# Two transformer layers on one core: 52 products of the identity in the openings of the attentions, and the projections' stores to DRAM on ScalarE's queue

## The chip, the core and the metric

The kernel runs on one core of one Trainium2 chip. Its engines are TensorE (PE in the profile), VectorE (DVE), ScalarE (ACT), GpSimd (POOL) and SyncE (SP), which here only issues DMAs. All run their own instruction streams and meet at semaphores. The metric is the device time of one execution in microseconds; several executions are timed and the median is told.

## What is computed

Input is x of 8 x 256 x 128 (float32), and x is changed six times in place:

```
x = x + 0.5 * L0_ffn(layernorm(x))      # 128 -> 64, per-channel 16-wide relu net, 64 -> 128
x = x + L0_attn(layernorm(x))           # 16 heads of 8, band of +0.1 near the diagonal, softmax
x = x + 0.5 * L0_ffn(layernorm(x))
x = x + 0.5 * L1_ffn(layernorm(x))      # FP4-quantised gate/up/down, 128 -> 352 -> 128
x = x + L1_attn(layernorm(x))           # 16 heads, low-rank q and k, causal softmax
x = x + 0.5 * L1_ffn(layernorm(x))
```

Each attention is `softmax(q k^T * scale + mask) v` over 256 rows, for 8 batches and 16 heads; the weights' products of L1 (`wq1`, `keffT`, `wk1`, `wv1` and so on) are made on the chip.

## The kernel before

All of x lies in SBUF as 16 tiles of 128 rows. The stages follow each other and each is a loop written out by hand with one step per group of tiles; every engine has its own order of work in the code, and there is no scheduler. Below, attention A is that of L0 and attention B that of L1.

**Projections** (`proj_phase`, four groups u = 0 to 3 of 512 columns). PE transposes the normalised tiles (L245), ACT copies them to `xT` (L251), PE makes q, k and v (L420, L424, L427). q and k are split into three bfloat16 parts, so that products of bfloat16 give float32 accuracy: ACT writes the first part (L435, `act_first`), DVE the rest `q_r`, `k_r` (L442, L444), ACT the second part (L449), POOL the third (L453). Then SP stores both to DRAM, six DMAs per group (`sp_save`, L462 and L464, 1 MB together). The body of step k does part of groups k, k-1 and k-2; SP's part of step k is the store of group k-2. `entrance` runs step 2, then `prefetch` on SP (it waits for the store of group 0, and then issues the 18 DMAs of `sp_stack`, L571 and L572, that load slots 0, 1 and 2 of `qst` and `kst` from DRAM with another layout), then steps 3, 4 and 5 interleaved with the two parts of the attention's opening (`front`). In projection A, steps 2 and 3 also end with three small products each of weights (L1456 on PE, their copies L1461 on ACT, counted by the semaphore `c_pc`).

**Attention.** It has 16 slots of 8 heads. A slot's work is in two passes. First the plain scores of its four pairs of heads (`pe_scores`, L597 and L598 in A, L600 to L604 in B, into PSUM banks 0 and 1 by turns), from which DVE takes row maxima (L733, L736, `dve_max`); a score for head h waits until the maximum of head h-2 is taken. The maxima go through POOL (`pool_split`), a transposing product on PE (`pe_maxT`, L669), ACT (`act_maxT`, L713) and a DMA (`sp_rows`, L583) into extra rows of `qst`. Then the shifted scores (`pe_shifted`, L617 to L628), which ACT turns into exponentials (L692), POOL masks, and PE multiplies by the values (`pe_values`, L643 to L649).

`front` does the first pass of slots 0 and 1 alone, 16 heads. `unit` n is the steady pattern: second pass of slot n with the first pass of slot n+2. Unit 0 has no previous slot, so it lacks a part of the values' products and the normalisation.

On SP the order around the opening is: store of group 0, 18 loads, stores of groups 1 and 2, `sp_rows` of slot 0, store of group 3, loads of slot 3.

## Time and profile before

| | us |
|---|---|
| median of 3 runs | 502.17 |
| the three runs | 497.94, 502.17, 507.01 |
| the profiled execution | 497.54 |
| its span, first to last instruction | 495.1 |
| PE busy | 414.6 (84%) |
| DVE busy | 349.8 (71%) |
| POOL busy | 302.4 (61%) |
| ACT busy | 284.3 (57%) |
| mean granted TensorE clock | 0.921 of full |

PE is busy as the profile counts it, with the ends of matmuls modelled, so the busy share also holds the latency of single products. Times in the trace are from the start of the span. The span is one execution; the outer time is 2.4 us longer. The granted clock is 1.00 at 2.4 GHz and 0.50 at 1.2 GHz.

### The profile page before, as it was taken

Reading aid. Unit: us, or ns where it says so; the run is one execution under the profiler, and the core shown is the slowest. Engines: PE = TensorE matmul, PEld = TensorE weight load, DVE = VectorE, ACT = ScalarE, POOL = GpSimd, SP = SyncE. Lnnn points to the kernel's source line nnn. Section 1 sums busy time; section 2 is a strip of 40 time slices with the busy share of each in tenths; the row PEclk is TensorE's granted clock in tenths of the full one; section 3 lists DMA queues with packets and bytes.
Section 4 is the critical chain, followed back from the end, with each engine's and each line's share of the span. In section 5 each row is a group of like instructions: output and inputs, shape, how many; then the busy total and the mean of one; then the engine's idle time right before and its main releaser. Section 6 shows DMA issues by size and latency. Waiting matters only on the chain.

```text
span 495.1 us, 11006 instructions
## 1 busy us (share of the span) xinstructions
PE 414.6 (84%) x3693; PEld 268.0 (54%) x3693; DVE 349.8 (71%) x876; ACT 284.3 (57%) x518; POOL 302.4 (61%) x575
## 2 busy tenths in 40 slices
PE   3997889999999985776879667789999999967965
PEld 1454425666666652344447445467777767535655
DVE  5768695887878851985699837765787887348982
ACT  5784605666666672647986324424557566677741
POOL 5324245777677773345899433535667677879961
PEclk9999956999999998989899859958999999989997
DMA  6000794322332100000000002694333332000001
GB/s 199 1 2 21 186 264 113 97 79 72 100 94 70 32 3 1 2 0 1 1 1 2 1 0 72 157 283 105 88 87 92 98 100 51 5 1 0 23 21 42
DMA packets 31122, 31.80 MB, mean 64 GB/s; under 512 B 4953, under 2 KB 26329, under 8 KB 31074
## 3 DMA queue, kind: packets, MB, share of 16 engines
q1 hardware_dynamic: 31074, 31.18, 23.5%
q8 instruction: 27, 0.44, 0.4%
q14 instruction: 21, 0.17, 0.1%
HBM read 21.30 MB, written 9.44 MB: 62 GB/s over the span
## 4 chain that ended last, share of the span: by engine, by line
PE 55%; POOL 13%; DVE 13%; issue 9%; ACT 6%; SPq 1%; DMA 1%; DVEq 0%; POOLq 0%; ACTq 0%
PE psum L643 6%; PE psum L297 4%; POOL hq L1353 4%; PE psum L597 3%; PE psum L627 3%; POOL hb_v L1348 3%; DVE nm L733 3%; PE psum L600 3%; PE psum L598 2%; PE psum L617 2%; PE psum L647 2%; DVE xn L232 2%; PE psum L618 2%; PE psum L420 2%; PE psum L285 2%
## 5 line engine op out<-in xcount | busy, mean ns | idle before, releaser
L692 ACT ACTIVATE h_sb<-psum 128x1024 f32<-128x1024 f32 (+1 forms) x128 | 110.7, 915 | 51.8 <-PE psum L618 26.9
L733 DVE TENSOR_REDUCE nm<-psum 128x2 f32<-128x512 f32 x128 | 82.2, 684 | 14.1 <-PE psum L598 12.8
L736 DVE TENSOR_REDUCE nm<-psum 128x3 f32<-128x384 f32 x128 | 65.5, 550 | 10.1 <-PE psum L604 9.0
L702 POOL TENSOR_TENSOR h_sb<-h_sb,bandw 128x512 f32<-128x512 f32 x48 | 61.0, 1271 | 0.0
L238 POOL TENSOR_TENSOR rstd<-veps,mhalf 128x4 f32<-128x4 f32 (+1 forms) x29 | 27.1, 934 | 44.6 <-DVE veps L224 43.8
L643 PE MATMUL psum<-h_sb,v_b 128*32 128x256 f32 x512 | 42.2, 402 | 4.6 <-POOL h_sb L702 4.1
L706 POOL TENSOR_SCALAR_AFFINE_SELECT h_sb<-h_sb 128x512 f32<-128x512 f32 x64 | 40.8, 637 | 0.0
L597 PE MATMUL psum<-kst,qst 72*128 72x256 bf16 x128 | 36.0, 299 | 3.5 <-DVE nm L733 2.7
L770 DVE RECIPROCAL rsum<-psum 128x16 f32<-128x16 f32 x32 | 8.2, 256 | 39.7 <-PE psum L659 39.7
L598 PE MATMUL psum<-kst,qst 72*128 72x256 bf16 x128 | 36.0, 298 | 0.0
L600 PE MATMUL psum<-kst,qst 72*128 72x128 bf16 x128 | 30.3, 236 | 6.5 <-DVE nm L736 5.3
L297 PE MATMUL psum<-h_sb,dw 128*64 128x256 f32 x256 | 33.2, 406 | 1.5 <-ACT h_sb L338 1.5
L601 PE MATMUL psum<-maskqk,identb 128*128 128x128 bf16 x128 | 29.9, 234 | 0.0
L604 PE MATMUL psum<-maskqk,identb 128*128 128x128 bf16 x128 | 29.8, 233 | 0.0
L602 PE MATMUL psum<-kst,qst 72*128 72x128 bf16 x128 | 29.8, 232 | 0.0
L603 PE MATMUL psum<-kst,qst 72*128 72x128 bf16 x128 | 29.5, 231 | 0.0
L338 ACT ACTIVATE h_sb<-s_sb,pk 128x512 f32<-128x512 f32 x40 | 29.1, 802 | 0.3
L245 PE MATMUL psum<-ident,xn 128*128 128x128 f32 x64 | 12.1, 320 | 19.7 <-DVE xn L232 14.5
L704 POOL TENSOR_TENSOR gate<-mhalf 128x1 f32<-128x1 f32 x64 | 12.4, 193 | 26.2 <-ACT h_sb L692 26.2
L1072 PE MATMUL psum<-wgT,fxT 128*128 128x352 f32 x64 | 24.6, 510 | 4.3 <-ACT fxT L1143 4.3
L718 ACT ACTIVATE ou<-psum 128x256 f32<-128x256 f32 x32 | 12.2, 383 | 27.4 <-PE psum L649 18.6
L297 PEld LDWEIGHTS psum<-h_sb,dw 128*64 128x64 f32 x256 | 17.8, 144 | 17.5 <-issue 7.4
(248 smaller groups left out, 1162.0 us busy)
## 6 DMA issues: line engine op xcount, KB each, us to landing
qst<-q_dram SPq DMA_DIRECT2D x96, 96.0 KB
kst<-k_dram SPq DMA_DIRECT2D x96, 96.0 KB
q_dram<-q_parts SPq DMA_DIRECT2D x16, 192.0 KB, 3.2
k_dram<-k_parts SPq DMA_DIRECT2D x16, 192.0 KB, 3.3
k_dram<-k_parts SPq DMA_DIRECT2D x16, 128.0 KB, 3.6
x<-in_L_attn_x SPq DMA_DIRECT2D x4, 256.0 KB, 4.4
out_x<-x SPq DMA_DIRECT2D x4, 256.0 KB, 2.3
pk<-in_packed SPq DMA_DIRECT2D x1, 689.5 KB, 5.8
```

Source lines behind the costliest of these rows:

```text
L297: last = nc.tensor.matmul(bank[2 + par][M * half:M * half + M, 0:256], dw2[:, p], h_sb[par][:, p, 256 * half:256 * half + 256], start=(p = ...
L597: nc.tensor.matmul(ps[:, 0:S], q[:, 0:P], k[:, 0:S], start=True, stop=True)
L598: last = nc.tensor.matmul(ps[:, S:2 * S], q[:, P:S], k[:, 0:S], start=True, stop=True)
L600: nc.tensor.matmul(ps[:, 0:P], q[:, 0:P], k[:, 0:P], start=True, stop=False)
L601: nc.tensor.matmul(ps[:, 0:P], identb[:], maskqk[:], start=False, stop=True)
L602: nc.tensor.matmul(ps[:, P:2 * P], q[:, P:S], k[:, 0:P], start=True, stop=True)
L643: nc.tensor.matmul(out[c], v[:, 0], pexp[2 * g + c // 2][:, c % 2, 0:S], start=(g == 0), stop=False)
L692: nc.scalar.activation(pexp[p][:, :, 0:w], psum[:, 4 + 2 * (p % 2):6 + 2 * (p % 2), 0:w], ACT.Exp, scale=scale).then_inc(sem("a_exp"), 1)
L702: ins = nc.gpsimd.tensor_tensor(wide, wide, bandw[:].unsqueeze(1).unsqueeze(1).to_broadcast([P, 2, 2, P]), ALU.mult)
L706: ins = nc.gpsimd.affine_select(out=diag, in_=diag, compare_op=ALU.is_ge, fill=0.0, base=0, pattern=[[0, 2], [0, 2], [1, P]], channel_mult ...
L733: nc.vector.tensor_reduce(nm[slot % 2][:, HEAD[h]], bank[e].rearrange("p (t k) -> p t k", t=2), AX.X, ALU.max, negate=True).then_inc(sem(" ...
L736: nc.vector.tensor_reduce(nm3[slot % 2][:, HEAD[h]], bank[e][:, 0:3 * P].rearrange("p (t k) -> p t k", t=3), AX.X, ALU.max, negate=True).t ...
```

## The change

Two things are changed.

1. `sp_save` becomes `act_save`: the six stores of each group are issued on ScalarE's own DMA queue, with the same waits (`p_qparts`, `p_kparts`), at the end of ACT's part of step k for group k-2. SP's body of the projection is gone. On ACT both parts of `front` now stand ahead of step 5, so that the copy for `sp_rows` of slot 0 comes ahead of the last store.
2. `pe_idle` issues products of the bfloat16 identity by four copies of itself (512 columns) into a PSUM bank that nobody reads. `pe_scores` calls it inside its loop over the two heads of a pair, so one stands behind each head's plain scores: 16 per attention in the two parts of `front`, and in unit 0 alone (`opening`) 8 more, and 2 among the shifted scores. That is 26 per attention, 52 in all. In `front` they write bank 6 (A) or bank 5 (B), and since bank 6 is also used by the weights' products, PE first waits until all six of these are copied (`c_pc`). In unit 0 they write bank 2.

```diff
-            def sp_save(sp, u, par):
+            def act_save(act, u, par):
...
-                    sp.dma_start(q_dram[inst, el].rearrange("a i d h t -> (a d h) i t"), parts[0][u % 4][:, e]).then_inc(sem(f"p_dram{u % 4}"), 16)
+                    nc.scalar.dma_start(q_dram[inst, el].rearrange("a i d h t -> (a d h) i t"), parts[0][u % 4][:, e]).then_inc(sem(f"p_dram{u % 4}"), 16)
...
                     act_first(act, k, par, 1, "k")
+                if there(2):
+                    act_save(act, k - 2, par)
                 for n in prepare.get(k - p0, []):
...
-            def sp_body(sp, k, par, there):
-                if there(2):
-                    sp_save(sp, k - 2, par)
...
+            def pe_idle(pe, n, b=6 if l0 else 5):
+
+                for _ in range(n):
+                    nc.tensor.matmul(bank[b], identb[:], identb[:].unsqueeze(1).to_broadcast([P, 4, P]), start=True, stop=True)
+
-            def pe_scores(pe, qd, slot, p):
+            def pe_scores(pe, qd, slot, p, idle=0, b=6 if l0 else 5):
...
                     last.then_inc(sem("a_s"), 1)
+                    pe_idle(pe, idle, b)
...
+                    opening = int(not has_prev)
                     if has_2:
-                        pe_scores(eng, *n2, 0)
+                        pe_scores(eng, *n2, 0, opening, 2)
                     pe_shifted(eng, qd, slot, 0)
+                    pe_idle(eng, opening, 2)
...
                 if which == "pe":
+                    if slot == 0:
+                        eng.wait_ge(sem("c_pc"), len(products) if l0 else len(products) + 3)
                     for p in range(PR):
-                        pe_scores(eng, q0, slot, p)
+                        pe_scores(eng, q0, slot, p, 1)
...
+                elif which == "act":
+                    at["front"](eng, which, 0)
+                    at["front"](eng, which, 1)
+                    run(ph, 5, 6)
```

How the instructions stand on ACT at the end of step 2 and the beginning of step 3 of projection A, before (`q_parts`, `k_parts` are the parts of q and k; `wq`, `wq1T`, `veff` the weights' products; the semaphores waited for are in brackets):

```order
L251 ACTIVATE xT<-psum 128x512 [waits p_vps,xT_ps]
L449 ACTIVATE k_parts<-k_r 128x2x256 [waits p_kr]
L435 ACTIVATE q_parts<-psum,bqs 128x2x256 [waits p_qps]
L435 ACTIVATE k_parts<-psum,pk 128x2x256 [waits p_kps]
L1461 ACTIVATE wq<-psum 128x128 [waits c_pe]
L1461 ACTIVATE wq1T<-psum 128x128 [waits c_pe]
L1461 ACTIVATE veff<-psum 64x128 [waits c_pe]
L449 ACTIVATE q_parts<-q_r 128x2x256 [waits p_qr]
L251 ACTIVATE xT<-psum 128x512 [waits p_vps,xT_ps]
```

The same place in the changed kernel:

```order
L435 ACTIVATE k_parts<-psum,pk 128x2x256 [waits p_kps]
L462 DMA q_dram<-q_parts 128x3x256 [waits p_kparts,p_qparts]
L464 DMA k_dram<-k_parts 128x3x256
L464 DMA k_dram<-k_parts 128x2x256
L462 DMA q_dram<-q_parts 128x3x256
L464 DMA k_dram<-k_parts 128x3x256
L464 DMA k_dram<-k_parts 128x2x256
L1470 ACTIVATE wq<-psum 128x128 [waits c_pe]
L1470 ACTIVATE wq1T<-psum 128x128 [waits c_pe]
L1470 ACTIVATE veff<-psum 64x128 [waits c_pe]
L449 ACTIVATE q_parts<-q_r 128x2x256 [waits p_qr]
L251 ACTIVATE xT<-psum 128x512 [waits p_vps,xT_ps]
```

The six stores of group 0 now stand between the first part of k of group 2 and all that ACT does for the weights and for group 3, whose `xT` comes last here; the same six stand again at the end of step 3, ahead of the copies of `keffT`, `wk` and `wv`. Projection B has the same order without the weights' products.

On PE at the end of projection A and the beginning of the opening, before (`keffT`, `veff` are weights' products, L597 and L598 the plain scores):

```order
L427 MATMUL psum<-pk,xT 128x128 x3
L1456 MATMUL psum<-wq1T,pk 64x128 [waits c_pc]
L1456 MATMUL psum<-keffT,pk 128x128 [waits c_pc]
L1456 MATMUL psum<-veff,pk 128x128 [waits c_pc]
L597 MATMUL psum<-kst,qst 128x256 [waits p_v,a_stack0,c_ba,c_masks]
L598 MATMUL psum<-kst,qst 128x256
```

The same place in the changed kernel:

```order
L427 MATMUL psum<-pk,xT 128x128 x3
L1465 MATMUL psum<-wq1T,pk 64x128 [waits c_pc]
L1465 MATMUL psum<-keffT,pk 128x128 [waits c_pc]
L1465 MATMUL psum<-veff,pk 128x128 [waits c_pc]
L600 MATMUL psum<-kst,qst 128x256 [waits c_pc,p_v,a_stack0,c_ba,c_masks]
L601 MATMUL psum<-kst,qst 128x256
L588 MATMUL psum<-identb 128x512
L600 MATMUL psum<-kst,qst 128x256
```

L588 is the added product, behind the two products of each head; the first score now waits for `c_pc` too.

## Rows read from the trace of the kernel before

**Rows 1.** Page, part 2: TensorE's granted clock in 40 slices of 12.4 us, in tenths

```profile
PEclk9999956999999998989899859958999999989997
```

**Rows 2.** Timeline, SP queue, projection A: start, us, engine, line, operation, names, count

```profile
47.75 0.40 SPq L462 DMA_DIRECT2D q_dram<-q_parts  x1
...
49.83 1.09 SPq L464 DMA_DIRECT2D k_dram<-k_parts  x2
...
52.87 0.35 SPq L571 DMA_DIRECT2D qst<-q_dram  x1
```

**Rows 3.** Timeline, end of projection A and its opening; in brackets idle and releaser

```profile
52.80 0.69 ACT L435 ACTIVATE k_parts<-psum,pk 128x512 bf16<-128x512 f32 x1 [0.17 <-PE psum L424]
...
54.33 0.28 ACT L1461 ACTIVATE wq<-psum 128x128 f32<-128x128 f32 x1 [0.84 <-PE psum L1456]
...
58.50 0.69 ACT L435 ACTIVATE k_parts<-psum,pk 128x512 bf16<-128x512 f32 x1 [0.17 <-PE psum L424]
...
59.75 0.27 ACT L1461 ACTIVATE keffT<-psum 64x128 f32<-64x128 f32 x1 [0.56 <-PE psum L1456]
...
60.72 0.28 PE L597 MATMUL psum<-kst,qst 72*128 72x256 bf16 x1
...
61.32 11.03 DVE L733 TENSOR_REDUCE nm<-psum 128x2 f32<-128x512 f32 x16
```

**Rows 4.** Timeline, PE: plain scores next to each other, at either clock

```profile
60.84 0.27 PE L598 MATMUL psum<-kst,qst 72*128 72x256 bf16 x1
...
79.42 0.42 PE L597 MATMUL psum<-kst,qst 72*128 72x256 bf16 x1
...
79.63 0.42 PE L598 MATMUL psum<-kst,qst 72*128 72x256 bf16 x1
```

**Rows 5.** Timeline, ACT: the first exponentials of units 0, 1 and 2 of A

```profile
73.90 1.94 ACT L692 ACTIVATE h_sb<-psum 128x1024 f32<-128x1024 f32 x2 [4.53 <-PE psum L618]
...
83.66 1.94 ACT L692 ACTIVATE h_sb<-psum 128x1024 f32<-128x1024 f32 x2 [2.97 <-PE psum L618]
...
90.64 1.94 ACT L692 ACTIVATE h_sb<-psum 128x1024 f32<-128x1024 f32 x2 [1.68 <-PE psum L618]
```

**Rows 6.** Windows: length, busy PE PEld DVE ACT POOL, then clock, DMA share, GB/s

```profile
62.00:63.00 1.00, 0.74 (x4) 0.24 (x4) 1.00 (x2) 0.14 (x1) 1.00 (x2) 0.72 1.12 252
...
66.00:67.00 1.00, 0.80 (x4) 0.26 (x4) 0.92 (x2) 0.00 (x0) 0.14 (x1) 0.50 1.12 329
...
82.00:83.00 1.00, 1.00 (x8) 0.54 (x5) 0.01 (x1) 0.00 (x0) 0.44 (x2) 0.54 0.79 172
```

**Rows 7.** Timeline, projection B and its opening

```profile
305.38 0.42 SPq L462 DMA_DIRECT2D q_dram<-q_parts  x1
...
310.42 0.60 ACT L435 ACTIVATE k_parts<-psum 128x512 bf16<-128x512 f32 x1 [0.26 <-PE psum L424]
...
311.74 0.34 SPq L571 DMA_DIRECT2D qst<-q_dram  x1
...
317.11 0.22 PE L600 MATMUL psum<-kst,qst 72*128 72x128 bf16 x1 [0.92 <-DVE v_all L474]
...
318.02 4.35 DVE L736 TENSOR_REDUCE nm<-psum 128x3 f32<-128x384 f32 x8
```

**Rows 8.** Timeline, B: the rows' DMA of slot 0 and who waits for it

```profile
324.98 0.27 ACT L713 ACTIVATE nmT<-psum 48x128 bf16<-48x128 f32 x1 [6.21 <-PE psum L669]
...
326.56 0.78 SPq L583 DMA_DIRECT2D qst<-nmT  x1
...
329.57 0.39 PE L627 MATMUL psum<-qst,kst 75*128 75x256 bf16 x1 [0.65 <-DMA qst<-nmT]
```

**Rows 9.** Timeline, ACT: the first exponentials of units 0, 1 and 2 of B

```profile
330.42 1.51 ACT L692 ACTIVATE h_sb<-psum 128x768 f32<-128x768 f32 x2 [3.87 <-PE psum L628]
...
339.27 1.51 ACT L692 ACTIVATE h_sb<-psum 128x768 f32<-128x768 f32 x2 [3.28 <-PE psum L628]
...
345.81 1.51 ACT L692 ACTIVATE h_sb<-psum 128x768 f32<-128x768 f32 x2 [1.44 <-PE psum L628]
```

More of the change, by code:

```diff
@@ L454, in pool_third @@
                                         ALU.subtract).then_inc(sem(f"p_{tag}parts"), 1)
-            def sp_save(sp, u, par):
-                sp.wait_ge(sem("p_qparts"), u + 1)
-                sp.wait_ge(sem("p_kparts"), u + 1)
+            def act_save(act, u, par):
+                act.wait_ge(sem("p_qparts"), u + 1)
+                act.wait_ge(sem("p_kparts"), u + 1)
                 for e in range(2):
                     el = bass.ds(2 * (u - p0) + e, 1)
-                    sp.dma_start(q_dram[inst, el].rearrange("a i d h t -> (a d h) i t"), parts[0][u % 4][:, e]).then_inc(sem(f"p_dram{u % 4}"), 16)
+                    nc.scalar.dma_start(q_dram[inst, el].rearrange("a i d h t -> (a d h) i t"), parts[0][u % 4][:, e]).then_inc(sem(f"p_dram{u % 4}"), 16)
                     for lo, hi in ((0, NPART), (NPART, NCYC)):
-                        sp.dma_start(k_dram[inst, el, lo:hi].rearrange("a j d h t -> (a d h) j t"),
+                        nc.scalar.dma_start(k_dram[inst, el, lo:hi].rearrange("a j d h t -> (a d h) j t"),
                                      parts[1][u % 4][:, e, 0:hi - lo]).then_inc(sem(f"p_dram{u % 4}"), 16)
@@ L530, in ahead @@
                     ln_pool(eng, nu0, 0, 4)
-            def sp_body(sp, k, par, there):
-                if there(2):
-                    sp_save(sp, k - 2, par)
-            return dict(pe=pe_body, act=act_body, dve=dve_body, pool=pool_body, sp=sp_body, first=p0, n=4, entry=entry, ahead=ahead)
+            return dict(pe=pe_body, act=act_body, dve=dve_body, pool=pool_body, first=p0, n=4, entry=entry, ahead=ahead)
         PR = HH // 2
@@ L827, in unit @@
                     if has_2:
-                        pe_scores(eng, *n2, 1)
+                        pe_scores(eng, *n2, 1, opening, 2)
                     if has_prev and l0:
@@ L831, in unit @@
                     if has_2:
-                        pe_scores(eng, *n2, 2)
+                        pe_scores(eng, *n2, 2, opening, 2)
                     if has_prev and not l0:
@@ L837, in unit @@
                     pe_shifted(eng, qd, slot, 2)
+                    pe_idle(eng, opening, 2)
                     pe_shifted(eng, qd, slot, 3)
@@ L843, in unit @@
                     if has_2:
-                        pe_scores(eng, *n2, 3)
+                        pe_scores(eng, *n2, 3, opening, 2)
                     pe_values(eng, qd, slot, 0)
```

## The prediction, made before the changed kernel ran

> **What bounds the kernel now.** I read the granted clock by slices first, then the timeline around the two slices groups in which it is low and the change acts, and last the windows. The clock is at 1.2 GHz through slices 5 and 6 and through slice 26 into 27 [rows 1], which are the openings of attention A (about 62 to 83 us) and B (322 to 339 us). In the openings two things are to be seen.
>
> First, when an opening starts. In A the first plain score runs at 60.72 us, 0.97 us behind the start of the copy of `keffT` on ACT (59.75), and DVE's row maxima begin at 61.32 [rows 3]. In B PE starts at 317.11 and DVE at 318.02 [rows 7]. So ACT's and PE's work at the projections' end sets the start. ACT has little slack there: between the first part of k of group 2 (52.80 + 0.69 = 53.49) and `wq` (54.33) it idles 0.84 us [rows 3].
>
> Second, what runs in it. DVE takes 16 maxima in 11.03 us, 0.69 each, without a gap [rows 3]: A's opening is bound by DVE, and the low clock costs it nothing. In B 8 maxima take 4.35 us, 0.54 each [rows 7]; 18 of them (16 of `front`, two of unit 0) would take 9.8 us, but PE's first shifted score comes at 329.57 [rows 8], 11.55 us after DVE's start. So B loses about 1.7 us there, 0.65 of it a wait for the rows' DMA. Unit 0 is then bound by PE: from its first exponentials to unit 1's it takes 9.76 us in A where the next unit takes 6.98 [rows 5], and 8.85 us in B where the next takes 6.54 [rows 9], although unit 0 has less work.
>
> **The stores on ACT.** SP issued the six stores of a group from 47.75 to 49.83 + 1.09 = 50.92, 3.2 us for six, and saw them landed at 52.87, 5.1 us after the first [rows 2]; in B the same took 305.38 to 311.74, 6.4 us [rows 7]. Nothing shows a DMA issued by ACT. Bounds: it costs ACT nothing (0), or what it costs SP (3.2 us for six). Both engines issue the same transfers by the same kind of instruction, so I take 3.2.
>
> *A.* The stores of group 0 stand behind ACT's k of group 2. They can be issued from 52.80 to 53.49 and end at 56.0 to 56.7, where `wq` ran at 54.33: 1.7 to 2.4 us late. The `xT` of group 3 is behind it, and with it PE's last projections, so ACT's last k moves from 58.50 to about 60.4. The stores of group 1 take ACT until 63.7, and only then comes `keffT` (59.75 before): 3.9 late. Behind it PE needs the same 0.97 us, and the new wait adds the copies of `wk` and `wv`, at most two of 0.27 us. The opening starts 4.3 us late (0 if issuing is free). The loads of slot 0 wait for the stores of group 0, now landed at 52.9 + 5.1 = 58.0; before they had from 52.87 to 60.72 and now have from 58.0 to 65.0, so they don't add.
>
> *B.* The stores of group 0 move from SP at 305.38 to ACT behind its k of group 2 at 310.42, 5 us later, and the 18 loads from 311.74 to 316.8 or later. Before, the loads of slot 0 had 5.4 us until PE started [rows 7]. Their six issues alone take 2.4 us (0.4 each by the spacing on SP), and then their data must land, now beside the stores of group 1. Bounds: 0 if they needed only 0.4 us of the 5.4, 5.9 with landing slowed by 0.8. I take 4.9 us. Here free issuing doesn't help much: the stores would still be 5 us late, 2.5 us of which I'd expect to remain.
>
> What SP gains: the rows' DMA of slot 0 in B was issued at 326.56 although ACT's copy ended at 325.25, since stores stood ahead of it on SP; PE waited 0.65 us for it [rows 8]. That goes: -0.65. The last stores now stand behind the copy for these rows on ACT and take 3.2 us, of the 4.53 us that ACT idles before the first exponentials in A [rows 5] and 3.87 in B [rows 9]; with that cover gone they would cost up to 3.2 us each. The stores of group 2 stand ahead of that copy, in ACT's idle time of 6.21 us [rows 8].
>
> **The products.** The trace has none of 512 columns in bfloat16. Scores of 256 columns follow each other in 0.12 us at 2.4 GHz (60.72, 60.84) and 0.21 at 1.2 (79.42, 79.63) [rows 3, 4]; so 0.22 to 0.24 and 0.42 us.
> At full clock, PE has per head in A 2 x 0.11 + 0.22 = 0.44 us of work against 0.69 on DVE, and in B 5 x 0.055 + 0.22 = 0.50 against 0.54. Both are hidden, in B barely. At half clock it is 0.85 in A (18 maxima would cost 2.9 us more) and 0.96 in B (18 would take 17.3 us, 5.8 more than the 11.55 of now).
> So all hangs on the clock. The hole comes first: PE's last projections end about when ACT copies their k (60.4 to 61.1 by the shift above), and the opening starts at 65.0: some 4 us with three small products in A, and by the same reckoning as much in B. The clock fell before with PE at 0.74 (62:63) [rows 6], so I expect 1.2 GHz at either opening's start. Behind it, PE at half clock stayed there with 0.80 busy as the page counts it, latency included (66:67), and rose at 82:83 at 1.00 [rows 6]. With the products PE at half clock has more work per head than DVE, thus no idle time, and I expect it back at 2.4 GHz some 5 us into the opening and from there to the end of unit 0, since products now fill the gaps.
> The sum: in A 5 us at 0.85 instead of 0.69 per head are 6 heads, +1.0. In B 5 us at 0.96 are 5 heads, the other 13 at 0.55 are 7.2 us: 12.2 against 11.55, +0.6. Unit 0 at full clock: 9.76 to 6.98 at best, -2.8, and ten products of 0.22 us in it, 2.2 us, mostly in the room left by the work that unit 0 lacks; I take -2.6. In B 8.85 to 6.54 at best, -2.3, I take -2.1. Bounds for unit 0 are from these to +4.2 - 0.6 = +3.6 each, if it stays at half clock with ten products of 0.42.
>
> A weighing by a page: the Trainium skill, "TensorE: Matmul & The Clock Gate", What's actually happening, says "the default state is throttled, and activity releases the throttle". By it even a low opening recovers under the added work, which this trace agrees with at 82.9 us, where the clock rose under full work. Without that rise the products would only be work at half clock, the third rival below.
>
> **Sum.** A: 4.3 + 1.0 - 2.6 = +2.7. B: 4.9 + 0.6 - 0.65 - 2.1 = +2.75. Together +5.5 us on the profiled execution's 497.54, 503.0 us. The median of the three runs is 4.6 us above that execution, and I carry the change over: 502.17 + 5.5 = 507.7, told as 507.5 us. All else is the same code, and all stages behind hang on the end of the stage before.
>
> **Rivals.**
> *ACT's issues are nearly free, or lie beside its other work.* For it: the ACT queue idles 0.84 us here and there [rows 3]. Then A starts on time, B 2.5 us late, and without A's hole the clock stays up there: A -2.8; B 2.5 - 1.05 (of the 1.7 in `front` what isn't the wait) - 0.65 - 2.1 = -1.3. Sum -4.1: 498, like the times below against the median.
> The Trainium skill, "DMA: Bandwidth & Descriptors", Issuing engines are not separate DMA queues, says that issuing from several engines saves only the sequencer's time, which is usually small beside the transfer. Here six issues took 3.2 us on SP, which is not small for an engine in the chain.
> *The delays are larger.* Loads and stores now meet on the DMA engines, which already show a share of 1.12 at 62:63 [rows 6]; the loads of slots 0 and 1 come 2 us later still in either attention, or the last stores run into the exponentials. +5.5 + 4.5: 512.
> *The clock stays at 1.2 GHz through the openings.* Then 9.2 of delay, 2.9 and 5.8 in `front` and 3.6 twice in the units less 0.65: +24.5: 527, much slower. Against it: the rise at 82.9 under like work. It decides from the point where the clock is not back by the end of `front`, which alone turns +5.5 into 5.5 + 1.9 + 5.2 = +12.6.
> *Faster by over 2%* needs 10 us: no delay at all in either, clock up all the time, which gives -2.8 - 1.7 - 2.3 = -6.8 (495), and 3 us more that I don't see. Both have a chance together in the numbers below.
>
> **How the numbers follow.** About 2% (10 us) is what a measurement of this kernel can tell from no change. Forecast 0.45 (its own range 503 to 512), free issues 0.20, larger delays 0.15, low clock 0.10, no delays and more 0.10. The range goes from 497.5 to 516: it leaves out the low clock and most of the last case. Faster by over 2% (below 492): half of the last case and a little of the free issues, 0.07. Slower by over 2% (above 512): the low clock, half of the larger delays, and some of the forecast, 0.25. Within: 0.68.
>
> **What will show it.** Right: six DMA issues on ACT's queue of about 0.5 us each between k of group 2 and `wq`; the opening of A starting 4 to 5 us behind the k of group 2 by comparison with before (60.72 - 52.80 = 7.9 us before, about 12.2 after), and of B (317.11 - 310.42 = 6.7 before, about 11.6 after) with PE waiting for `kst` or `qst`; the clock low for 3 to 7 us in each opening and then 1.00 up to unit 1; unit 0 of about 7 us. Wrong: issues of 0.1 us, or openings that start where they did; a clock at 0.50 in unit 0, or one that never falls; DVE's maxima spaced by more than 0.70 us in A at full clock; other stages longer than before.

## The result, and the profile of the changed kernel

| | before | changed |
|---|---|---|
| median, us (10 runs each) | 503.71 (495.99 to 508.89) | 505.30 (501.92 to 506.81) |
| profiled execution, us | 497.54 | 501.86 |
| its span, us | 495.1 | 499.7 |
| mean granted clock | 0.921 | 0.936 |

The ratio is 1.0117, 95% interval 1.0071 to 1.0162: slower, by less than the 2% that count as a change. It compares only undisturbed runs of the two kernels, and the medians hold slower ones of the kernel before, which is why it lies above the ratio of the two medians.

The page of the changed kernel first: the granted clock by slices of 12.5 us, the new DMA queue, the chain by engine, and one line of the issues.

```profile
PEclk9999879999999996889799958889999999989997
...
q10 hardware_dynamic: 17152, 8.39, 6.1%
...
PE 53%; POOL 13%; DVE 11%; issue 9%; ACT 7%; DMA 3%; ACTq 2%; SPq 0%; DVEq 0%; POOLq 0%
...
q_dram<-q_parts ACTq DMA_DIRECT2D x16, 192.0 KB, 3.5
```

8.39 MB have moved to a queue of their own (q10). ACT's queue now has 2% of the chain that ended last, where it had 0%, and DMA 3% where it had 1%. The low clock of the openings is shorter, not gone: counted from 0, slices 4 and 5 read 8 and 7, where 5 and 6 read 5 and 6 before [rows 1], and slices 24 to 27 read 8889 where they read 9958. By windows of 1 us the clock is low for about 7 us in each opening, and for about 3 us more at the end of each projection; before it was low for about 20 us in A and 17 in B. The mean clock is higher and the time is longer all the same.

**The opening of A.** Timeline of the changed kernel, all engines mixed, columns as in [rows 3]:

```profile
51.21 0.69 ACT L435 ACTIVATE k_parts<-psum,pk 128x512 bf16<-128x512 f32 x1 [0.17 <-PE psum L424]
51.27 0.43 ACTq L462 DMA_DIRECT2D q_dram<-q_parts  x1
...
53.38 1.11 ACTq L464 DMA_DIRECT2D k_dram<-k_parts  x2
54.53 0.28 ACT L1470 ACTIVATE wq<-psum 128x128 f32<-128x128 f32 x1 [2.64 <-issue]
...
54.86 0.43 PE L1465 MATMUL psum<-pk 128*64 128x128 f32 x2 [1.70 <-ACT wq L1470]
...
58.06 1.91 PE L424 MATMUL psum<-xT,pk 128*128 128x512 f32 x2
...
60.01 0.69 ACT L435 ACTIVATE k_parts<-psum,pk 128x512 bf16<-128x512 f32 x1 [1.02 <-PE psum L424]
60.07 0.42 ACTq L462 DMA_DIRECT2D q_dram<-q_parts  x1
...
61.72 0.92 ACTq L462 DMA_DIRECT2D q_dram<-q_parts  x1
61.79 0.93 SPq L570 DMA_DIRECT2D kst<-k_dram  x1
62.66 1.73 ACTq L464 DMA_DIRECT2D k_dram<-k_parts  x2
...
64.44 0.27 ACT L1470 ACTIVATE keffT<-psum 64x128 f32<-64x128 f32 x1 [3.75 <-issue]
...
66.56 0.37 PE L600 MATMUL psum<-kst,qst 72*128 72x256 bf16 x1 [0.57 <-ACT wv L1470]
...
67.18 0.69 DVE L737 TENSOR_REDUCE nm<-psum 128x2 f32<-128x512 f32 x1 [3.92 <-PE psum L601]
```

Read it from k of group 2 (51.21). The six stores of group 0 take ACT's queue from 51.27 to 54.49, 3.2 us, and `wq` starts 3.3 us behind k where it started 1.5 behind it before [rows 3]. PE waits 1.70 us for `wq`. The k product of group 3 then takes 1.91 us for its two halves, at the lower clock, where the same pair took 1.02 us at the higher one (the rows of `both_holes_filled` below show it). So ACT's k of group 3 comes 8.80 us behind k of group 2; before, 5.70. The second six stores meet SP's loads: an issue of 192 KB takes 0.92 us on ACT beside one of 0.93 us on SP, and all six take from 60.07 to 64.39, 4.3 us. ACT's other work idles 3.75 us ahead of `keffT`, which stands behind them. The first maximum comes 15.97 us behind k of group 2; before it was 8.52.

Three windows of the opening, columns as in [rows 6]:

```profile
66.00:67.00 1.00, 0.44 (x3) 0.35 (x4) 0.00 (x0) 0.98 (x3) 0.10 (x1) 0.50 0.83 275
68.00:69.00 1.00, 1.00 (x4) 0.43 (x4) 0.80 (x2) 0.00 (x0) 1.00 (x2) 0.50 0.74 201
72.00:73.00 1.00, 0.92 (x6) 0.40 (x6) 1.00 (x2) 0.00 (x0) 0.00 (x0) 1.00 1.04 284
```

The opening starts at 1.2 GHz and is back at 2.4 GHz by 72 us. The exponentials that answer to [rows 5]:

```profile
79.43 1.94 ACT L696 ACTIVATE h_sb<-psum 128x1024 f32<-128x1024 f32 x2 [3.92 <-PE psum L622]
...
86.78 1.94 ACT L696 ACTIVATE h_sb<-psum 128x1024 f32<-128x1024 f32 x2 [1.84 <-PE psum L622]
...
93.84 1.94 ACT L696 ACTIVATE h_sb<-psum 128x1024 f32<-128x1024 f32 x2 [1.68 <-PE psum L622]
```

Unit 0 takes 7.35 us (9.76 before), unit 1 takes 7.06 (6.98).

**The opening of B**, timeline, to be read beside [rows 7]:

```profile
314.55 0.60 ACT L435 ACTIVATE k_parts<-psum 128x512 bf16<-128x512 f32 x1 [0.26 <-PE psum L424]
314.61 0.39 ACTq L462 DMA_DIRECT2D q_dram<-q_parts  x1
...
319.74 0.31 SPq L569 DMA_DIRECT2D qst<-q_dram  x1
...
325.34 0.22 PE L603 MATMUL psum<-kst,qst 72*128 72x128 bf16 x1 [1.77 <-DMA kst<-k_dram]
...
325.90 1.02 DVE L740 TENSOR_REDUCE nm<-psum 128x3 f32<-128x384 f32 x2 [0.41 <-PE psum L607]
```

The loads of slot 0 begin 5.2 us behind k of group 2 (1.3 before) and PE ends waiting for them, 1.77 us for `kst`. The first maximum comes 11.35 us behind k of group 2 (7.60 before). What follows on ACT's queue and engine, with [rows 8, 9]:

```profile
333.91 0.27 ACT L717 ACTIVATE nmT<-psum 48x128 bf16<-48x128 f32 x1 [6.54 <-PE psum L673]
333.97 0.90 ACTq L462 DMA_DIRECT2D q_dram<-q_parts  x1
...
336.58 1.86 ACTq L464 DMA_DIRECT2D k_dram<-k_parts  x2
338.53 1.28 ACT L696 ACT_TABLE_LOAD   x1 [4.35 <-issue]
339.82 1.51 ACT L696 ACTIVATE h_sb<-psum 128x768 f32<-128x768 f32 x2
...
344.79 1.51 ACT L696 ACTIVATE h_sb<-psum 128x768 f32<-128x768 f32 x2 [1.85 <-PE psum L632]
...
351.33 1.51 ACT L696 ACTIVATE h_sb<-psum 128x768 f32<-128x768 f32 x2 [1.44 <-PE psum L632]
```

The last stores and the load of ACT's function table now stand one behind the other ahead of the first exponentials, with no idle time between the table load and them. These come 13.92 us behind the first maximum (12.40 before). Unit 0 then takes 4.97 us (8.85), and unit 1 takes 6.54, as before.

### The profile page after: what moved, and what is told of

It reads as the page before. It is cut to its first block, busy times and chain, and to the rows that moved or that the text cites. A ratio compares the mean times of both kernels' runs of the same rounds, so it can differ in the third digit from the quotient of the medians.

```text
span 499.7 us, 11111 instructions
## 1 busy us (share of the span) xinstructions
PE 417.2 (83%) x3745; PEld 269.7 (54%) x3745; DVE 348.6 (70%) x876; ACT 284.0 (57%) x518; POOL 302.2 (60%) x575
## 3 DMA queue, kind: packets, MB, share of 16 engines
q10 hardware_dynamic: 17152, 8.39, 6.1%
## 4 chain that ended last, share of the span: by engine, by line
PE 53%; POOL 13%; DVE 11%; issue 9%; ACT 7%; DMA 3%; ACTq 2%; SPq 0%; DVEq 0%; POOLq 0%
PE psum L647 6%; POOL hq L1362 4%; PE psum L600 3%; PE psum L631 3%; PE psum L297 3%; PE psum L603 3%; POOL hb_v L1357 2%; PE psum L621 2%; PE psum L651 2%; PE psum L601 2%; ACT h_sb L338 2%; DVE nm L737 2%; PE psum L420 2%; PE psum L622 2%; PE psum L588 2%
## 5 line engine op out<-in xcount | busy, mean ns | idle before, releaser
L600 PE MATMUL psum<-kst,qst 72*128 72x256 bf16 x128 | 34.0, 283 | 2.1 <-DVE nm L737 0.6
L603 PE MATMUL psum<-kst,qst 72*128 72x128 bf16 x128 | 29.2, 228 | 5.2 <-DVE nm L740 3.3
L601 PE MATMUL psum<-kst,qst 72*128 72x256 bf16 x128 | 33.5, 278 | 0.0
L297 PE MATMUL psum<-h_sb,dw 128*64 128x256 f32 x256 | 31.1, 385 | 1.2 <-ACT h_sb L338 1.1
L453 POOL TENSOR_TENSOR q_parts<-q_r,q_parts 128x512 bf16<-128x512 f32 x8 | 9.4, 1171 | 33.1 <-ACT q_parts L449 33.1
L604 PE MATMUL psum<-maskqk,identb 128*128 128x128 bf16 x128 | 28.5, 223 | 0.0
L607 PE MATMUL psum<-maskqk,identb 128*128 128x128 bf16 x128 | 28.4, 222 | 0.0
L605 PE MATMUL psum<-kst,qst 72*128 72x128 bf16 x128 | 28.4, 222 | 0.0
L606 PE MATMUL psum<-kst,qst 72*128 72x128 bf16 x128 | 28.1, 219 | 0.0
L245 PE MATMUL psum<-ident,xn 128*128 128x128 f32 x64 | 12.5, 328 | 17.9 <-DVE xn L232 12.7
L708 POOL TENSOR_TENSOR gate<-mhalf 128x1 f32<-128x1 f32 x64 | 12.4, 193 | 23.5 <-ACT h_sb L696 23.5
```

Source lines behind the costliest of these rows:

```text
L297: last = nc.tensor.matmul(bank[2 + par][M * half:M * half + M, 0:256], dw2[:, p], h_sb[par][:, p, 256 * half:256 * half + 256], start=(p = ...
L600: nc.tensor.matmul(ps[:, 0:S], q[:, 0:P], k[:, 0:S], start=True, stop=True)
L601: last = nc.tensor.matmul(ps[:, S:2 * S], q[:, P:S], k[:, 0:S], start=True, stop=True)
L603: nc.tensor.matmul(ps[:, 0:P], q[:, 0:P], k[:, 0:P], start=True, stop=False)
L604: nc.tensor.matmul(ps[:, 0:P], identb[:], maskqk[:], start=False, stop=True)
```

## Where the time went

I cut the span at rows that every kernel has. "A" and "B" run from ACT's first part of k of group 2 to the first exponentials of unit 2, so each holds an opening and units 0 and 1. "Between" runs from the exponentials of the last slot of attention A to the last write of `g_sb` in the feed-forward behind it.

| us | up to k of group 2 in A | A | between | B | rest | span |
|---|---|---|---|---|---|---|
| before | 52.8 | 37.8 | 46.7 | 35.4 | 322.4 | 495.1 |
| changed | 51.2 | 42.6 | 47.8 | 36.8 | 321.3 | 499.7 |
| difference | -1.6 | +4.8 | +1.1 | +1.4 | -1.1 | +4.6 |

Each column comes from one profiled execution per kernel, so it shows where the time went in that execution, with no interval. A and B together lost 6.2 us. The other stages run the same code. The 1.6 us ahead of A are not of the clock, which was 1.00 up to 57 us in either kernel, and stay unexplained; "between" goes with how long the clock is low in it, as told under experiments 5 to 7.

## The experiments

All eleven kernels compute the whole output. Their ratios are to the kernel before, run beside them on the same chip. The columns A, B and "between" are those of the table above, again from one execution each.

| kernel | ratio, 95% interval | A | B | between |
|---|---|---|---|---|
| the change | 1.0117 (1.0071 to 1.0162) | 42.6 | 36.8 | 47.8 |
| `stores_only` | 1.0205 (1.0141 to 1.0269) | 44.5 | 38.7 | 46.6 |
| `products_only` | 0.9942 (0.9903 to 0.9980) | 34.9 | 37.2 | 48.1 |
| `group0_on_sp` | 0.9988 (0.9963 to 1.0014) | 38.5 | 33.7 | 48.0 |
| `group2_on_act` | 0.9920 (0.9889 to 0.9951) | 36.2 | 32.0 | 48.2 |
| `loads_first` | 0.9869 (0.9804 to 0.9934) | 35.3 | 31.8 | 48.2 |
| `last_stores_on_sp` | 1.0241 (1.0169 to 1.0313) | 42.5 | 37.0 | 50.6 |
| `last_stores_behind_loads` | 1.0129 (1.0079 to 1.0178) | 41.3 | 35.9 | 46.7 |
| `front_products` | 1.0076 (1.0036 to 1.0116) | 38.2 | 36.5 | 48.3 |
| `half_products` | 1.0020 (0.9977 to 1.0062) | 39.7 | 31.4 | 48.2 |
| `hole_filled` | 1.0107 (1.0071 to 1.0142) | 40.9 | 36.7 | 49.0 |
| `both_holes_filled` | 1.0089 (1.0034 to 1.0144) | 40.0 | 36.0 | 46.6 |

### 1 and 2. One half of the change alone

My theory was that the stores on ACT cost more than the products give. Rival: the products cost time themselves. In `stores_only` the added products are gone, and with them the wait for `c_pc` ahead of the first score:

```diff
-                for _ in range(n):
+                for _ in range(0):
```

> The stores on ACT as in the change, none of the products and no wait for c_pc. Theory: A's opening starts 4.3 to 6 us late, B's 4 to 5, the last stores of B stand ahead of the table load and the first exponentials and cost up to 2 us, the rows' wait of 0.65 us goes; the clock is low in the openings as before. Sum +9.5 us, ratio 1.019 (1.014 to 1.024). Rival (ACT hides the stores, and the loss of the changed kernel is the products'): ratio 1.000 to 1.005.

Measured 1.0205: the stores alone cost about 10 us. A's first maximum comes 15.13 us behind k of group 2, and unit 0 takes 9.64 us, as it did before (9.76).

In `products_only` all stores go back to SP, in the order of before, and the 52 products stay:

```diff
-                if there(2):
-                    act_save(act, k - 2, par)
...
+            def sp_body(sp, k, par, there):
+                if there(2):
+                    sp_save(sp, k - 2, par)
```

> The 52 products and the wait for c_pc stay, the stores go back to SP as before. Theory (delays by the stores on ACT, cover by the products): with no hole ahead of the openings the products keep the clock at 1.00 from the opening's start; A gains 2.6 to 2.8 us in unit 0, B 1.0 in front and 2.1 in unit 0; the rows' DMA in B still waits behind stores on SP. Sum -5.5 us, ratio to before 0.989 (0.985 to 0.994); A's opening starts 0.5 us late at most by the new wait. Rival (the products are the loss: 52 of 0.22 to 0.42 us on PE's path, 11 us or more): ratio 1.01 or above. Rival (the clock doesn't follow the products): openings at 0.50 as before, ratio 1.00 to 1.02.

Measured 0.9942: a gain, half of what I expected. A gives its 2.9 us. B gives nothing (37.2 against 35.4). The timeline of PE, then of SP, and two windows of this kernel (all in B) say why:

```profile
333.30 0.23 PE L605 MATMUL psum<-kst,qst 72*128 72x128 bf16 x1 [1.74 <-DMA kst<-k_dram]
```

```profile
324.02 0.38 SPq L462 DMA_DIRECT2D q_dram<-q_parts  x1
...
326.08 1.08 SPq L464 DMA_DIRECT2D k_dram<-k_parts  x2
327.25 0.41 SPq L571 DMA_DIRECT2D qst<-q_dram  x1
```

```profile
332.00:333.00 1.00, 0.00 (x0) 0.00 (x0) 0.00 (x0) 0.00 (x0) 0.67 (x4) 1.00 0.78 179
334.00:335.00 1.00, 1.00 (x8) 0.81 (x7) 0.89 (x2) 0.24 (x1) 0.00 (x0) 0.50 0.79 160
```

Once unit 0 runs at full clock, unit 1's plain scores ask for the loads of slot 3 earlier than these come: SP issues them at 327.25, behind the stores of group 3 (324.02 to 327.16). PE stands idle for 1.74 us and the clock falls to 1.2 GHz behind it, for about 10 us. In the kernel before, SP issued these loads 13.6 us behind B's first maximum, later than here (11.9), and PE didn't wait for them. A faster unit 0 has run into a transfer that had been hidden. In A the same wait is 0.46 us, and the clock doesn't fall.

### 3 and 4. Which group's stores cost

`group0_on_sp` puts the stores of group 0 back on SP and leaves those of groups 1 to 3 on ACT. `group2_on_act` leaves only group 2 on ACT, and ACT's order there is again that of the kernel before.

```diff
-                if there(2):
+                if there(2) and k - 2 - p0 in (1, 2, 3):
```

> Products as in the change; the stores of group 0 by SP, at their old place, those of groups 1, 2 and 3 by ACT. It tells the late data (the loads of slot 0 wait for the stores of group 0) from ACT's time for issuing (group 1 ahead of keffT in A). Theory: in A the stores of group 1 still hold keffT back 3 to 4 us; in B the loads come in time and the opening starts as before, but the last stores ahead of the exponentials still cost up to 2 us. A +3.5 - 2.6 + 0.5, B -3 + 1.5: sum 0, ratio 1.000 (0.995 to 1.005). If it is the late data alone: ratio 0.990. If it is ACT's issuing in every group: ratio 1.006 or above.

```diff
-                if there(2):
+                if there(2) and k - 2 - p0 in (2,):
```

> Products as in the change; only the stores of group 2 are issued by ACT, those of groups 0, 1 and 3 by SP as before. Nothing of it stands ahead of an opening's start on ACT, and in B SP reaches the rows' DMA without the stores of group 2 ahead of it. Theory: -0.65 us against products_only by the rows' wait in B, so -6 us against before, ratio 0.988 (0.983 to 0.994). Rival (stores and loads meeting on two queues slow each other, wherever they are issued): slower than products_only by 2 us, ratio 0.993 or above.

The stores of group 0 on ACT cost 4.1 us in A (42.6 to 38.5) and 3.1 in B (36.8 to 33.7); those of groups 1 and 3 cost 2.3 and 1.7 more. With group 0 back on SP, B's first maximum comes 7.60 us behind k of group 2, exactly as before, so all of B's late opening is of these stores; in A it comes 11.36 us behind, where it was 15.97 in the changed kernel and 8.52 before. The stores of group 2 fall into ACT's idle time in the opening. B takes 32.0 us with them on ACT and 37.2 with them on SP: SP then reaches the loads of slot 3 sooner, and of PE's wait of 1.74 us for them 0.72 is left, behind which the clock stays up. A takes 1.3 us more than with all stores on SP (36.2 against 34.9), with about 3 us of low clock in its opening. The whole kernels can't be told apart by their ratios (0.9920 and 0.9942, the intervals overlap), so the gain of group 2 on ACT is shown for stretch B of one execution only.

### 5 to 7. The last stores and slot 3's loads

`loads_first` takes `group2_on_act` and puts SP's stores of group 3 behind the loads of slot 3:

```diff
+                if there(2) and k - 2 - p0 not in (2, 3):
+                    sp_save(sp, k - 2, par)
...
+                        if which == "sp" and slot == 1:
+                            saved(eng, 1)
...
+                    if not has_prev:
+                        store_last(eng)
```

> As group2_on_act, and on SP the loads of slot 3 stand ahead of the stores of group 3 instead of behind them, waiting for group 0's stores alone. In products_only PE waited 1.7 us for these loads in B's unit 0 and the clock then fell for 10.2 us. Theory (the products' gain is given back where loads of slot 3 come late): in A and B unit 0 ends without a wait for a load and the clock stays at 1.00 after it; 1 to 3 us under group2_on_act, ratio to before 0.988 (0.984 to 0.992). Rival (nothing of it was in group2_on_act, whose unit 0 took 7.42 us): same as group2_on_act, 0.992.

Measured 0.9869: it beats the kernel before and the changed one. That it also beats `group2_on_act` isn't shown, since the interval reaches to 0.9934 and holds the rival's 0.992. In the traces PE waited for slot 3's loads for 0.56 us in A and 0.72 in B with `group2_on_act`, and doesn't wait for them here; A takes 35.3 us for 36.2, B 31.8 for 32.0. The SP queue and ACT of this kernel in B, from two timelines:

```profile
324.00 0.76 SPq L599 DMA_DIRECT2D qst<-nmT  x1
324.81 0.45 SPq L587 DMA_DIRECT2D qst<-q_dram  x1
...
327.40 0.41 SPq L473 DMA_DIRECT2D q_dram<-q_parts  x1
```

```profile
323.99 1.28 ACT L714 ACT_TABLE_LOAD   x1
328.01 1.51 ACT L714 ACTIVATE h_sb<-psum 128x768 f32<-128x768 f32 x2 [2.73 <-PE psum L650]
...
334.83 1.51 ACT L714 ACTIVATE h_sb<-psum 128x768 f32<-128x768 f32 x2 [2.03 <-PE psum L650]
```

The loads of slot 3 are issued right behind the rows' DMA, and the stores follow at 327.40. The exponentials come 10.88 us behind the first maximum, and the table load lies in ACT's idle time.

`last_stores_on_sp` is the changed kernel with the stores of group 3 on SP, ahead of the loads of slot 3:

```diff
-                if there(2):
+                if there(2) and k - 2 - p0 in (0, 1, 2):
```

> The changed kernel with the stores of group 3 back on SP, behind the rows' DMA of slot 0; groups 0, 1, 2 stay on ACT. Theory (in B the last stores and then the table load, 4.4 + 1.3 us, stand ahead of the first exponentials and uncover about 2 us): in B the first exponentials come 10.5 to 12 us behind DVE's first maximum instead of 13.9; total 1 to 2 us under the changed kernel, ratio to before 1.008 (1.003 to 1.012). Rival (unit 0 catches up anyway, since its end hangs on PE and on slot 3's loads): as the changed kernel, 1.012.

It was slower still, 1.0241. In B this is a draw (37.0 against 36.8): the first exponentials come 11.68 us behind the first maximum instead of 13.92, and unit 0 takes 7.51 us instead of 4.97, with PE waiting 0.81 us for slot 3's loads. So the last stores on ACT cost less than I thought, since unit 0 catches up. About 3 us more appeared where nothing was changed, in the stretch "between". `last_stores_behind_loads` separates the two:

```diff
-                if there(2):
+                if there(2) and k - 2 - p0 in (0, 1, 2):
...
+                    if not has_prev:
+                        store_last(eng)
```

> The changed kernel, with the stores of group 3 alone back on SyncE's queue, and this time behind the loads of slot 3 instead of ahead of them; the loads of slot 3 wait only for the stores of group 0. Everything else (groups 0 to 2 on ScalarE, all 52 products) stays. Theory (slot 3's loads late behind the last stores end unit 0 of B, and the stores ahead of the exponentials on ScalarE cost as well): max to first exponentials in B 13.9 to about 12, unit 0 of B 5.0 as now or little more, so the stretch of B from k2 to unit 2 about 34 instead of 36.8, and unit 0 of A as in the changed kernel; ratio to the kernel before about 1.006. The stretch of the feed-forward behind A, which took 50.6 us with the last stores on SP and 47.8 in the changed kernel, is a second sample here: 47.8 if it has nothing to do with the place of these stores. Rival (the last stores on ScalarE cost nothing, since unit 0 catches up): B stays at 36.8, ratio 1.012.

B takes 35.9, between my 34 and the rival's 36.8. From the first maximum to unit 1's exponentials it takes 18.09 us (11.14 + 6.95) against 18.89 in the changed kernel: the last stores on ACT cost 0.8 us there, not 2.8. In A the same stretch is 19.99 against 19.60, so nothing. The ratio, 1.0129, can't be told from that of the change. "Between" took 46.7 us, so the 50.6 did not come from taking the last stores off ACT. In the traces it goes with the time for which the clock is low in it: 46.6 to 46.7 us where it is low for about 7 us (before, `stores_only`, this kernel and `both_holes_filled`), 47.8 to 48.3 where for about 17 (the change and the six others), and 49.0 (`hole_filled`) and 50.6 where for about 20. The last two differ by 1.6 us at the same length of low clock, so its length isn't the whole of it.

### 8 and 9. How many products, and how wide

`front_products` has `group2_on_act`'s stores and none of the ten products in unit 0 of either attention; `half_products` is `loads_first` with products of 256 columns:

```diff
-                    opening = int(not has_prev)
+                    opening = 0
```

> As group2_on_act, but the 20 products in the units 0 are left out; the 32 behind the heads of front stay. Theory (once at 2.4 GHz, unit 0's own work keeps the clock there): the unit has up to 2.2 us less on PE, yet lacks cover behind its waits; same within 0.5%, ratio 0.990 (0.985 to 0.997). Rival (the products of unit 0 are what holds the clock): clock at 0.50 in unit 0 in A or B, 2.5 us or more slower than group2_on_act, ratio 0.997 or above.

```diff
-                    nc.tensor.matmul(bank[b], identb[:], identb[:].unsqueeze(1).to_broadcast([P, 4, P]), start=True, stop=True)
+                    nc.tensor.matmul(bank[b][:, 0:2 * P], identb[:], identb[:].unsqueeze(1).to_broadcast([P, 2, P]), start=True, stop=True)
```

> The fastest kernel so far (all 52 products; stores of groups 0, 1 and 3 on SyncE, those of group 2 on ScalarE, the last ones behind slot 3's loads), with each added product 256 columns wide instead of 512. Theory: the products' use is that TensorE stays at 2.4 GHz through the openings and unit 0. If half the width still holds the clock, the openings stay at 34.9 to 35.3 us (A, k2 to unit 2) and 31.8 (B) and the ratio is about 0.987 to 0.990. If it doesn't, the granted clock goes to 0.50 for some us in either opening or unit 0, as without the products in unit 0, and the ratio is 0.997 or more.

Both lose the clock, in different places. Without the products in unit 0 it falls in unit 0 of A and in unit 1 of B, for about 10 us each: A's unit 0 takes 9.96 us and B's unit 1 takes 10.58, and the ratio goes from 0.9920 to 1.0076. In A it falls at 75 us, ahead of any wait for a load. In B it falls behind a wait of 2.66 us for slot 3's loads (0.72 in `group2_on_act`), since unit 0 without the products is sooner at them; so there the missing products and the late loads aren't separated. With half the width B is as fast as in `loads_first` (31.4 against 31.8), but A takes 4.4 us more. The clock there is low for about 20 us. Windows of `half_products` in A:

```profile
66.00:67.00 1.00, 1.00 (x6) 0.47 (x6) 1.00 (x2) 0.00 (x0) 0.91 (x2) 0.50 0.97 285
...
84.00:85.00 1.00, 1.00 (x12) 0.51 (x16) 0.50 (x1) 0.00 (x0) 0.35 (x2) 0.50 0.65 205
86.00:87.00 1.00, 1.00 (x12) 0.86 (x9) 0.95 (x2) 0.37 (x1) 0.00 (x0) 1.00 0.66 152
```

PE reads 1.00 busy in all three, and the clock is 0.50 in two of them, 18 us apart. In the changed kernel it came back within 5 us of the opening's start under products of 512 columns. So the products' width mattered here, and the busy share as the page counts it didn't tell whether the clock would come back.

### 10 and 11. Filling the holes ahead of the openings

`hole_filled` is the changed kernel with 13 more products in A, ahead of the weights' products that wait for `keffT`, and 8 in B, ahead of the first score. `both_holes_filled` adds 7 in A, where PE waits for `wq`:

```diff
+                    if n == 4:
+                        for _ in range(13):
+                            nc.tensor.matmul(bank[6], identb[:], identb[:].unsqueeze(1).to_broadcast([P, 4, P]), start=True, stop=True)
...
+                        if not l0:
+                            pe_idle(eng, 8)
```

> The changed kernel with 13 more products of the identity on PE in A, ahead of the product that waits for keffT's copy, and 8 more in B right ahead of the opening's first score. They fill the holes in which PE waits for ACT's stores and for the loads. Theory (the clock falls in these holes, and the openings' first heads pay for it): A's and B's openings start at 1.00 instead of 0.50; 5 heads at 0.69 instead of 0.85 and 4 at 0.55 instead of 0.96; 2 us under the changed kernel, ratio 1.008 (1.003 to 1.013). Rival (the delay alone is the loss and the first heads' clock is no part of it): the same as the changed kernel, 1.012, or slower by what the products add.

```diff
+                    if n == 2:
+                        pe.wait_ge(sem("p_qr"), 2)
+                        for _ in range(7):
+                            nc.tensor.matmul(bank[3], identb[:], identb[:].unsqueeze(1).to_broadcast([P, 4, P]), start=True, stop=True)
```

> The changed kernel with the products ahead of the openings that filled TensorE's last hole (13 in A, 8 in B), and 7 more in A, into bank 3, ahead of the weights' third product, where TensorE waits for the copies of the weights behind ScalarE's first six stores. Theory (the second projection group behind that wait ran at 1.2 GHz because of the wait): the projections of group 3 run at 2.4 GHz, ScalarE's k of group 3 comes about 1.5 us earlier than in the changed kernel (60.01 minus 51.21 = 8.8 us behind k2 now, about 7.3 then), the stretch of A 40.9 to about 39.5; ratio about 1.007. Rival (the second stores on ScalarE take the time back, or the low clock there hides behind the stores): A stays at 40.9 and the ratio at 1.011.

In `hole_filled` A's opening runs at full clock throughout. The first exponentials come 11.22 us behind the first maximum, 1.03 less than in the changed kernel; that is the price of its low start. In B the 8 products themselves hold up the first score, from 10.79 us behind k of group 2 to 11.43, and the stretch is the same (36.7 against 36.8). In `both_holes_filled` the projections of group 3 run at full clock too:

```profile
56.10 1.68 PE L488 MATMUL psum<-identb 128*128 128x512 bf16 x7
56.78 0.28 ACT L1479 ACTIVATE wq<-psum 128x128 f32<-128x128 f32 x1 [2.65 <-PE psum L1474]
...
57.71 0.43 PE L1474 MATMUL psum<-pk 128*64 128x128 f32 x2
...
60.46 1.02 PE L424 MATMUL psum<-xT,pk 128*128 128x512 f32 x2
```

The k product takes 1.02 us instead of 1.91. ACT's k of group 3 comes 8.07 us behind k of group 2, 0.7 sooner than in either of the others, of the 1.5 I expected, since the 7 products end later than `wq` is there and hold up the next product by about 0.6 us. A's first maximum comes 14.35 us behind k of group 2, where it took 15.30 in `hole_filled`. By the ratios (1.0107 and 1.0089) neither kernel can be told from the change; what the holes cost is read from A alone. A is 7.7 us longer in the changed kernel than with all stores on SP (42.6 against 34.9), and filling the holes gives back 2.6 of them. The holes are a smaller part of the loss than the issues on ACT that make them.

## Why the prediction was right, and where it was off

The forecast, +5.5 us and 507.5 us (a ratio of 1.011), was borne out by 1.0117; the profiled execution took 501.86 us for 503.0. The mechanism, stores on ACT that delay both openings against products that shorten the units 0, was borne out by experiments 1 to 4. That the total came so close is in part luck, as the terms show. Term by term, with the same rows on either side:

| term | predicted | in the profile |
|---|---|---|
| A, late opening | +4.3 | +7.45 (15.97 - 8.52) |
| A, first maximum to first exponentials | +1.0 | -0.33 (12.25 - 12.58) |
| A, unit 0 | -2.6 | -2.41 (7.35 - 9.76) |
| B, late opening | +4.9 | +3.75 (11.35 - 7.60) |
| B, first maximum to first exponentials | +0.6 - 0.65 | +1.52 (13.92 - 12.40) |
| B, unit 0 | -2.1 | -3.88 (4.97 - 8.85) |
| all the rest | 0 | -1.5 |

**Right.** An issue on ACT costs what it costs on SP: 3.2 us for six, 51.27 to 54.49. The stores of group 0 delay ACT's chain in A and the loads in B, and PE waits for `kst` there. The clock falls ahead of A's opening and early in B's, and comes back some 5 us into either. Heads at half clock in A are spaced 0.85 us, and unit 0 is at 7.35 us. The rival "ACT's issues are nearly free" falls by the six issues and by experiment 1. The rival "the clock stays at 1.2 GHz" was real as a danger: `half_products` shows it in A's opening and unit 0, and `front_products` in A's unit 0 and B's unit 1. The products as added were enough. One sign of being wrong that I had named did appear: a stage that nothing touched, "between", was 1.1 us longer.

**A's late opening, the mis-sized term (+4.3, it was +7.45).** Three pieces make up the 3.15 us:
- ACT's k of group 3 was to move by 1.9 us and moved by 3.1 (8.80 - 5.70). The stores delayed group 3's `xT` by 1.8 us, as put, but from `xT` to this k it then took 3.98 us instead of 2.65. I let the hole fall behind the last projections. A hole came sooner, while PE waits for `wq` behind the first six stores, and the projections of group 3 ran at 1.2 GHz. `both_holes_filled` shows it: without that hole k of group 3 comes at 8.07.
- The second six stores were put at 3.3 us and took 4.3, beside SP's loads; in `group0_on_sp`, where SP had just issued its last load, the same six took 3.2 (58.90 to 62.14). I counted the meeting of loads and stores only for the data's landing, in a rival, and not for the issues on an engine's own path.
- From `keffT` to the first maximum it took 2.74 us, where I had 1.57 + 0.54: the weights' last products ran at half clock too (0.79 and 0.63 us for 0.48 and 0.38).

That is 1.2, 1.1 and 0.6 us; the rest is that I told 4.3 for a sum of 3.95 and at most 0.54.

**A's opening and cover.** The low start did cost 1.0 us, as `hole_filled` shows. The step that failed is "the low clock costs it nothing", said of the opening before the change. `nmT` is ACT's copy of slot 0's maxima; its rows before, in the changed kernel and in `hole_filled`, from timelines of ACT, and `hole_filled`'s first maxima from one of DVE:

```profile
69.10 0.27 ACT L713 ACTIVATE nmT<-psum 48x128 bf16<-48x128 f32 x1 [6.96 <-PE psum L669]
```

```profile
75.23 0.27 ACT L717 ACTIVATE nmT<-psum 48x128 bf16<-48x128 f32 x1 [7.90 <-PE psum L673]
```

```profile
75.07 0.27 ACT L720 ACTIVATE nmT<-psum 48x128 bf16<-48x128 f32 x1 [6.63 <-PE psum L676]
```

```profile
68.07 4.28 DVE L740 TENSOR_REDUCE nm<-psum 128x2 f32<-128x512 f32 x7 [3.22 <-PE psum L604]
```

From the first maximum to `nmT` it took 7.78 us before (69.10 - 61.32) and 7.00 in `hole_filled` (75.07 - 68.07). It took 7.00 as well in `products_only`, `front_products` and `both_holes_filled`, in all of which the clock was 1.00 in that stretch. So 0.78 us of low clock stood in the opening before, though DVE's maxima had no gap. Behind `nmT` PE's shifted scores run at full clock now too: up to the exponentials it took 4.20 us (79.43 - 75.23) against 4.80 before. The last stores were hidden there, as put.

**B.** The loads were less late than I took (3.75, inside my bounds of 0 to 5.9): they began 3.9 us later relative to k of group 2, and the stores of group 1 slowed them little. The step that failed is the cover behind them, the last stores, which the sum had at nothing and the text at up to 3.2 us. The last six stores took 333.97 to 338.44, the slowest of them 0.9 us each beside SP's, and the table load of 1.28 us, which I did not name, could not run ahead of them: from `nmT` to the exponentials it took 5.91 us, and 3.75 and 3.08 in the two kernels with these stores on SP. Of PE's wait for the rows' DMA, which I took to go whole, 0.33 of 0.65 us stayed. Unit 0 made up most of it. `last_stores_behind_loads` puts the net cost at 0.8 us.

**What no step had.** The faster unit 0 asks for slot 3's loads earlier than SP, still issuing group 3's stores, brings them. In the changed kernel it doesn't show, because SP's stores are gone. In B it takes back the gain of the products alone; `group2_on_act` has most of it removed, and `loads_first` all. The total came out closer than its parts by luck: the errors in A (+3.15, -1.33, +0.19) and B (-1.15, +1.57, -1.78) and in the stages elsewhere (-1.5) nearly cancel.

The Trainium skill, "DMA: Bandwidth & Descriptors", Issuing engines are not separate DMA queues, says that DMAs from several engines interleave on the same 16 engines and that a second issuer only saves sequencer time. The trace fits shared engines and does not prove them: the issues of both queues go to 0.9 us at 61.7 us, but single issues of 0.77 and 0.83 us stand on SP's queue in the kernel before too (64.03, 322.94), where ACT issued none.

Open: what lengthens single issues, and why the clock is low for 7 us in one kernel and 17 or 20 in another in the stage behind A, which no edit touched.

## What to carry to other kernels

A DMA issue is work for the engine that makes it: put it where that engine has idle time that is not on the path. Here six issues ahead of a copy that PE waits for cost about 4 us in A, the same six, late for the loads behind them, 3 us in B, and six where the engine waited anyway went with 5.2 us less in B and 1.3 more in A. Products that keep TensorE at 2.4 GHz pay only if what the faster stage asks for next is already under way, so look for its next transfer before adding them. When an engine is delayed, ask what the wait does to the clock of the work behind it, not only of the work you have in view.

## What the runs showed of the hardware

- Issues on ACT's queue cost as much as on SP's, mostly 0.38 to 0.57 us each. Where SP's loads were being issued meanwhile, six took 4.3 us, with single ones of either queue at 0.73 to 0.93 us (61.72 to 65.23 us); where they had just ended, 3.2 us (`group0_on_sp`).
- ACT's load of its function table (1.28 us) ran in its idle time when no issues stood ahead of it (323.99, `loads_first`), and right ahead of the first exponentials when six did (338.53).
- In A of `half_products` TensorE's granted clock stayed at 1.2 GHz for about 20 us of opening and unit 0, with PE 1.00 busy in each of the six windows of it that were read. With products twice as wide it was low for about 3 us (`loads_first`).
- A kernel with the higher mean clock (0.936 against 0.921) was the slower one.
